# One transfer of 2 MB for every two units of a weight ring

## The diff under test

Two adjacent units become one transfer of 2 MB, with a row of 16 KB for each partition, into two adjacent slots. SyncE issues it once PE has finished both units that held the slots. There is one arrival semaphore for each pair of slots, and ScalarE waits on it ahead of the first unit of a pair. The host lays the weights out to suit. The order of the work on ScalarE, VectorE and PE is the same.

```diff
-        arrived = [sem(f"arrived{i}") for i in range(SLOTS)]
+        arrived = [sem(f"arrived{i}") for i in range(SLOTS // 2)]
...
-            def load(tile, g, src):
-                need(sp, mm_done, subs_before(tile) + 2 * g - 2 * SLOTS + 2)
-                slot = UNITS * tile[1] + g
-                sp.dma_start(ring[:, slot, :], src).then_inc(arrived[slot], 16)
+            def load(tile, h, src):
+                need(sp, mm_done, subs_before(tile) + 4 * h - 2 * SLOTS + 4)
+                pair = UNITS // 2 * tile[1] + h
+                sp.dma_start(ring[:, 2 * pair:2 * pair + 2, :], src.rearrange("p (s n) -> p s n", s=2)
+                             ).then_inc(arrived[pair], 16)
             def tile_rows(tile, w, d):
-                for g in range(4):
-                    load(tile, g, w[d, g])
+                for h in range(2):
+                    load(tile, h, w[d, h])
...
             def high(tile, g):
                 r, odd = tile
                 slot = UNITS * odd + g
-                act.wait_ge(arrived[slot], 16 * (r + 1))
+                if g % 2 == 0:
+                    act.wait_ge(arrived[slot // 2], 16 * (r + 1))
...
-        w = arrays[n].reshape(4, PIECE, 128, DIM, M)
-        arrays[n] = np.ascontiguousarray(w.transpose(3, 0, 2, 1, 4)).reshape(DIM, 4, 128, PIECE * M)
-    w = arrays["L0_conv_Wo"].reshape(PIX, CH, HP, DIM, FEAT)
-    arrays["L0_conv_Wo"] = np.ascontiguousarray(w.transpose(3, 1, 0, 2, 4)).reshape(DIM, CH, 128, FEAT)
+        w = arrays[n].reshape(2, 2 * PIECE, 128, DIM, M)
+        arrays[n] = np.ascontiguousarray(w.transpose(3, 0, 2, 1, 4)).reshape(DIM, 2, 128, 2 * PIECE * M)
+    w = arrays["L0_conv_Wo"].reshape(PIX, 2, CH // 2, HP, DIM, FEAT)
+    arrays["L0_conv_Wo"] = np.ascontiguousarray(w.transpose(4, 1, 0, 3, 2, 5)).reshape(DIM, 2, 128, 2 * FEAT)
```

## The program it belongs to

```python
q = _proj_heads(xn, Wq, bq); k = _proj_heads(xn, Wk, bk); v = _proj_heads(xn, Wv, bv)
q_fft = jnp.fft.rfft2(_x_to_patch(q)); k_fft = jnp.fft.rfft2(_x_to_patch(k))
out = jnp.fft.irfft2(q_fft * k_fft, s=(P, P))
o = v * _ln(_patch_to_x(out), ln2_scale, ln2_bias)
y = _patch_conv(o.transpose(0, 2, 3, 1, 4).reshape(B, H, W, HEADS * DIM), Wo, bo)
# a second block follows: rfftn, 16 x 16 modes times `kernel`, irfftn, a 1 x 1 convolution, gelu
```

## Where the time went without the edit

| | before |
|---|---|
| time, median of 3 runs | 1706.38 us (1704.76 to 1709.4) |
| the profiled execution | 1708.48 us, span 1706.7 us |
| PE busy | 1646.9 us (96%) |
| VectorE busy | 1466.7 us (86%) |
| ScalarE busy | 1171.2 us (69%) |
| bytes moved | 544.50 MB, mean 319 GB/s over the span |
| chain that ended last | PE 94%, DVE 3% |

### One profiled run, no edit

The page is one execution under the profiler, slowest core; times in us unless marked ns, Lnnn a source line. Parts: engine busy times, 40 slices in busy tenths (PEclk is TensorE's granted clock), DMA queues, the critical chain, the costliest instruction groups (busy, mean ns, idle before and its releaser), DMA issues.

```text
span 1706.7 us, 21566 instructions
## 1 busy us (share of the span) xinstructions
PE 1646.9 (96%) x7286; PEld 1315.1 (77%) x7286; DVE 1466.7 (86%) x1068; ACT 1171.2 (69%) x872; POOL 18.8 (1%) x26
## 2 busy tenths in 40 slices
PE   2999999999999999999998999999999999999888
PEld 2777777777777777777776888888888888888686
DVE  6888888888888888888888999999999999999573
ACT  4877676776776767767765777777777777777421
POOL 0000000000000000000000000000000000000021
PEclk9999999999999999999999999999999999999879
DMA  6888888888889888888886999999999999999300
GB/s 264 329 331 309 330 313 318 324 313 315 331 309 331 313 316 323 317 312 333 309 314 257 378 374 378 379 373 378 376 376 382 377 342 414 422 377 360 136 1 26
DMA packets 75267, 544.50 MB, mean 319 GB/s; under 512 B 8370, under 2 KB 8499, under 8 KB 9396
## 3 DMA queue, kind: packets, MB, share of 16 engines
q1 hardware_dynamic: 74964, 543.02, 83.6%
q10 hardware_dynamic: 288, 1.28, 0.2%
HBM read 543.22 MB, written 1.05 MB: 319 GB/s over the span
## 4 chain that ended last, share of the span: by engine, by line
PE 94%; DVE 3%; issue 1%; ACT 1%; DMA 1%; POOL 0%; SPq 0%; DVEq 0%; ACTq 0%; POOLq 0%
PE bank L881 27%; PE bank L883 27%; PE bank L882 27%; PE bank L900 2%; PE bank L906 2%; PE bank L911 2%; PE bank L916 2%; PE bank L917 2%; PE bank L1048 1%; PE bank L948 1%; PE bank L1005 1%; PE bank L1074 1%; DVE w_lo L634 1%; DMA store<-in_x 1%; PE bank L1012 0%
## 5 line engine op out<-in xcount | busy, mean ns | idle before, releaser
L634 DVE TENSOR_TENSOR w_lo<-arena,w_hi 128x2048 fp32r<-128x2048 f32 x512 | 1157.4, 2285 | 120.5 <-ACT w_hi L358 118.1
L358 ACT ACTIVATE w_hi<-arena 128x2048 fp32r<-128x2048 f32 x512 | 968.3, 1910 | 205.3 <-PE bank L883 196.9
L881 PE MATMUL bank<-w_hi,x_hi 128*128 128x512 f32 x1536 | 643.8, 419 | 1.9 <-DVE x_lo L621 1.9
L883 PE MATMUL bank<-w_hi,x_lo 128*128 128x512 f32 x1536 | 600.4, 391 | 0.0
L882 PE MATMUL bank<-w_lo,x_hi 128*128 128x512 f32 x1536 | 599.3, 390 | 0.0
L881 PEld LDWEIGHTS bank<-w_hi,x_hi 128*128 128x128 f32 x1536 | 288.6, 188 | 82.3 <-issue 23.1
L882 PEld LDWEIGHTS bank<-w_lo,x_hi 128*128 128x128 f32 x1536 | 288.7, 188 | 79.1 <-issue 23.0
L883 PEld LDWEIGHTS bank<-w_hi,x_lo 128*128 128x128 f32 x1536 | 288.2, 188 | 61.9
L881 PE MATMUL bank<-w_hi,o_hi 128*128 128x512 f32 x512 | 204.9, 400 | 12.4 <-DVE w_lo L634 12.4
L883 PE MATMUL bank<-w_hi,o_lo 128*128 128x512 f32 x512 | 201.9, 394 | 0.0
L882 PE MATMUL bank<-w_lo,o_hi 128*128 128x512 f32 x512 | 201.4, 393 | 0.0
(11 more groups left out here) (136 smaller groups left out, 797.7 us busy)
## 6 DMA issues: line engine op xcount, KB each, us to landing
arena<-in_L_conv_Wq SPq DMA_DIRECT2D x128, 1024.0 KB, 4.8
arena<-in_L_conv_Wk SPq DMA_DIRECT2D x128, 1024.0 KB, 4.8
arena<-in_L_conv_Wv SPq DMA_DIRECT2D x128, 1024.0 KB, 4.8
arena<-in_L_conv_Wo SPq DMA_DIRECT2D x128, 1024.0 KB, 4.8
store<-in_L_conv_kernel SPq DMA_DIRECT2D x1, 2048.0 KB, 14.7
store<-in_end_const SPq DMA_DIRECT2D x1, 1556.0 KB
store<-in_x SPq DMA_DIRECT2D x2, 512.0 KB, 7.2
store<-in_L_conv_bo ACTq DMA_DIRECT2D x1, 1024.0 KB, 9.4
```

What stands on the lines that cost most here:

```text
L358: s_.activation(w_hi[:, g, :], ring[:, slot, :], ACT.Copy).then_inc(hi_done, 1)
L634: v.tensor_tensor(w_lo[:, slot, :], ring[:, slot, :], w_hi[:, g, :].bitcast(f32), ALU.subtract).then_inc(lo_done, 1)
L881: t_.matmul(acc, a_hi, hi, start=start, stop=False)
L883: last = t_.matmul(acc, a_lo, hi, start=False, stop=stop)
```

## On the chip

Slower: a run takes 0.53% more time than it did.

The changed kernel takes 1717.12 us, median of 6 runs (1715.46 to 1720.06). The kernel before, timed beside it, takes 1707.89 us, median of 6 runs (1704.76 to 1713.13). The ratio is 1.0053, with a 95% interval of 1.0035 to 1.0072: slower by about 9 us.

A forecast was written before the change was run, and what follows sets the result against it. The prediction took PE to set the pace, with transfers running at its demand. It added 5 us at v tile 24 and 2.5 at the last output tile to 1706.4, about 1713.9; predicted 1713 us, 1705 to 1721 in 8 cases of 10.

The forecast's parts named there:

- The steady stretches don't move: Steady stretch of the second half: PE busy 370.00 of 370.00 us sets the pace, so larger rows gain nothing.
- Both halves of the pairing cost slack: In the ring: a pair's first unit is issued 2.77 us later and arrives about 2.5 us later, with the second.
- A pair lands 7.3 us after its issue: Weight transfers: 7.3 us to land, against 4.8 for a unit; the transfer ahead of the kernel load ends 2.5 us later.
- PE stands still for 5 us at v tile 24: At v tile 24, behind the 2 MB load: two delays of 2.5 us each make PE stand still for 5 us.
- another 2.5 us: Behind the 2 MB load: the first unit of v tile 24 comes another 2.5 us later, with its partner.
- the sum: Whole kernel: 1706.4 + 5 + 2.5, about 1713.9 us.
- PE waits 2.5 us more at the last output tile: Last output tile, behind 1.5 MB of constants: the first unit comes 2.5 us later and PE waits that much more.
- The way to no loss: At both stalls: pair rows pass among the load's, or 16 KB rows move faster; about 1707 us, within 0.3% chance 0.36.

## Looking back

### Why the prediction was right, and where its sizes were off

The main cause is the load of 2 MB that goes through the same queue as the weights ahead of v tile 24, together with a ring that has less slack in pairs than in single units. With all but 64 of the 8192 columns of that load left out, the changed kernel took 1706.98 us, ratio 0.9998 (0.9985 to 1.001) to the unchanged one; with the load it takes 1717.12 us. The kernel before doesn't mind the load: with the same columns left out it took 1708.22 us, ratio 1.0001 (0.9989 to 1.0013) to the kernel with the whole load.

The mechanism is a debt of transfer time: while the load runs, the ring (the eight slots for the weights) gets next to nothing new. The load goes into 64 partitions, and the rate falls to 207 GB/s while it runs; by that rate its 2.10 MB cost 10.1 us. The Trainium skill, page "SBUF — State Buffer", section "Door 1: The DMA port swizzle", says that partitions 0 to 63 reach only 8 of the 16 ports that DMA writes through, and so get half the bandwidth. The trace agrees: 207 GB/s in that stretch, 422 GB/s right behind it.

Before the change, the ring just covered this debt: VectorE finished the first unit of v tile 24 at 1416.42 us and PE turned to it at 1416.59, and the transfers then worked the debt off at 422 GB/s over 80 us, with PE busy throughout. In pairs the ring can't cover it. The first pair of the tile took 19.80 us to land, PE stood still for 7.58 us, and behind the stall the transfers had nothing to catch up: 373 GB/s, the pace of PE.

Point by point:

- **The steady stretches don't move, and larger rows gain nothing there.** Right. PE is busy 370.00 of 370.00 us before and after, and a pass (one v tile and one output tile) takes 22.25 us in both. ScalarE waited 53.7 us in all for pairs over the whole run, with little of it on the path except at v tile 24 and the last tile.
- **Both halves of the pairing cost slack: later issue and later arrival.** Right. With 1 MB transfers, issuing two together alone made PE wait 2.71 us at v tile 24, a joint arrival alone 2.76 us, both 5.13 us. The times were 1710.05, 1713.1 and 1716.7 us, against 1708.53 us before.
- **A pair lands 7.3 us after its issue, so the transfer ahead of the load ends 2.5 us later.** Too small: pairs took 7.7 us in the first half, 9.0 and 9.3 us (medians of the two matrices) in the second. The pair ahead of the load was issued at 1395.31 us and ended ScalarE's wait at 1405.41, some 10 us later, and the load landed 20.0 us after its issue in place of 14.7, so 5.3 us later and not 2.5. That is the term which was mis-sized.
- **PE stands still for 5 us at v tile 24.** The place was right and the size too small: 7.58 us. With transfers of 1 MB in both halves of the pairing it was 5.13 us, the size that was forecast; the rest came with the single transfer of 2 MB. It lies ahead of the load's end: the load landed after 20.0 us, against 16.5 with transfers of 1 MB. Behind the load the forecast of another 2.5 us held: the first pair came 4.7 us after it, where the first unit had come 2.3 us after it.
- **What the sum left out:** the clock behind the stall. The two passes lost 10.37 us and the stall was 7.58, so 2.8 us were lost while PE ran: the granted clock was 0.52 in the 6 us from 1425 us on, and a matmul of 512 columns took 0.43 us in place of 0.23. These are the levels of 1.2 and 2.4 GHz. The Trainium skill, page "TensorE: Matmul & The Clock Gate", section "Wait — 56ns, not 53.3ns?", gives 426.7 ns from start to start for 512 columns at the lower one; the trace's 0.43 us agrees.
- **PE waits 2.5 us more at the last output tile.** Too large: 0.84 us (5.00 to 5.84). In the kernel before, the first unit had landed before ScalarE came to it, and PE's 5.00 us there were the time of ScalarE's and VectorE's own steps; so most of the pair's delay fell into time in which nobody waited for it (ScalarE then waited 0.74 us).
- **The way to no loss: pair rows pass among those of the load, or 16 KB rows move faster.** It didn't come. The pair behind the load landed 4.7 us after it (1415.9 and 1420.6 us, from the issues and their times to landing), so it wasn't slipped in between. The transfers of 2 MB with rows of 16 KB are somewhat faster while the ring fills at the start (438 GB/s against 421 to 429 from 6 to 18 us), but the run gained nothing by it: v tile 23 began 0.80 us later than before.

The place and the kind of the loss were forecast rightly; that the sum came as near as it did, 1713.9 against 1717.12 us, is in part luck. It lacked 2.6 us of stall and 2.8 us of clock and had 1.7 us too much at the last tile, which cancels a part. It also started from 1706.4 us, where the kernel before took 1707.89 beside the changed one, and the end of the kernel, whose clock varies from run to run, took 3.1 us less in the profile of after than in that of before: the two passes and the last tile alone lost 11.2 us there.

What stays open: why cutting the load into eight parts over the four passes before v tile 24 didn't help. The changed kernel took 1718.2 us with that: the stall at v tile 24 was gone, but each of those passes became 2.1 to 2.5 us longer, with short waits of PE (4.2 us in all) and the DMA engines busy throughout at 369 GB/s. By the rates above, a pass of 8.39 MB at 422 GB/s and 0.52 MB at 207 GB/s needs 22.4 us as an estimate, and the passes took 24.3 to 24.8 us; the runs don't show why the rate stayed so low. So in pairs the load cost 9 to 10 us either way, in one place or in eight; the load cut into eight was not run in the kernel before. Nor do they show why a pair takes 9.0 to 9.3 us to land in the second half, where it takes 7.7 in the first.

### What to carry to other kernels

Where the compute engine sets the pace, as in this kernel, the size of a transfer is a question of slack, not of rate: count for each slot the time from being free to being needed, and take off issue, landing, the steps in between and the longest thing that shares the queue. Merging transfers pays for fewer issues with one unit's delay at the issue and one at the arrival. Look for the place where the slack is used up already: here it was a single load of 2 MB, and the average over the weight tiles didn't show it. Spreading that load in the same queue didn't bring the slack back.

### What the runs showed of the hardware that was not expected

- A load of 2 MB into 64 partitions ran at 207 GB/s and held up everything behind it in the queue for some 10 us; cut into eight, 256 KB took 14.7 us to land among the pairs, and the passes lost 9.2 us in place of 10.37.
- TensorE paid for its stalls again when it went on: the granted clock was 0.74 and 0.76 in the 6.6 and 6.9 us behind the stalls of 2.71 and 2.76 us, and 0.52 in the 6 us behind that of 7.58 us.
- The end of the kernel, the same work in every run, took 102.5 to 107.3 us, at a granted clock from 0.92 down to 0.87; these 4.8 us are more than half of the 9.2 us that were studied.
